# Keys and values projected from the raw columns, scale and bias applied behind the projection

**Profiler page.** One profiled execution on the slowest core, in us unless ns is written; L12 is line 12 of the kernel. 1 busy time (PEld: TensorE's weight loads), 2 busy tenths in 40 slices (PEclk: granted clock), 3 DMA queues, 4 the chain that ended last, 5 costly groups with the idle time before them and its releaser, 6 DMA issues.

```text
span 90.5 us, 1739 instructions; the slowest of 8 cores (87.1 to 90.5 us)
## 1 busy us (share of the span) xinstructions
PE 73.9 (82%) x680; PEld 57.0 (63%) x680; DVE 58.9 (65%) x132; ACT 41.4 (46%) x80; POOL 42.3 (47%) x43
## 2 busy tenths in 40 slices
PE   5757006997999989997899796999939899989970
PEld 5555005885999867886689584877714537864530
DVE  0042650357969997699999997999997867010061
ACT  0501040229469367954479165285423806265400
POOL 2018044033508610899999999899940024000000
PEclk9999955555599999999999999999999999999999
DMA  1998989993000000000000000000000000000003
GB/s 22 240 244 171 175 135 339 405 326 164 0 4 7 0 0 0 7 0 0 0 0 11 0 0 0 0 7 4 0 0 7 0 0 0 0 0 0 0 0 120
DMA packets 2696, 5.40 MB, mean 60 GB/s; under 512 B 360, under 2 KB 880, under 8 KB 2560
## 3 DMA queue, kind: packets, MB, share of 16 engines
q1 hardware_dynamic: 2320, 5.06, 20.1%
q10 hardware_dynamic: 336, 0.20, 1.1%
q0 software_dynamic: 32, 0.03, 0.1%
HBM read 5.02 MB, written 0.27 MB: 58 GB/s over the span
## 4 chain that ended last, share of the span: by engine, by line
DVE 41%; PE 29%; DMA 14%; SPq 4%; ACT 3%; issue 3%; POOL 2%; POOLq 1%; DVEq 0%
DMA xT<-in_xcol 14%; DVE hb L797 7%; DVE ksq L718 5%; DVE xln L696 5%; PE ps L1248 4%; DVE qphi L751 4%; DVE ksum L811 3%; DVE sc L689 3%; PE ps L964 3%; PE ps L936 2%; DVE xs L708 2%; PE ps L1175 2%; DVE ks L712 2%; PE ps L1242 2%; PE ps L1264 2%
## 5 line engine op out<-in xcount | busy, mean ns | idle before, releaser
L936 PE MATMUL ps<-xT,tokw 128*128 128x256 f32 x16 | 6.4, 536 | 7.3 <-DMA xT<-in_xcol 7.3
L529 ACT ACTIVATE kphi<-ps 128x1024 f32<-128x1024 f32 (+1 forms) x9 | 9.2, 1024 | 6.5 <-PE ps L1049 5.2
L417 POOL TENSOR_TENSOR rs<-vw,mhalf 128x2 f32<-128x2 f32 (+1 forms) x5 | 3.4, 671 | 17.5 <-DVE vw L684 17.5
L412 POOL TENSOR_TENSOR ksum<-ksum,kphi 128x1024 f32<-128x1024 f32 x4 | 10.2, 2550 | 0.0
L936 PEld LDWEIGHTS ps<-xT,tokw 128*128 128x128 f32 x16 | 3.7, 256 | 8.5 <-DMA xT<-in_xcol 6.2
L1039 PE MATMUL ps<-quad,ks 64*128 64x256 f32 (+1 forms) x108 | 8.5, 290 | 0.0
L388 POOL TENSOR_TENSOR vs<-vs 128x256 f32<-128x256 f32 (+1 forms) x8 | 7.6, 945 | 0.4
L1039 PEld LDWEIGHTS ps<-quad,ks 64*128 64x128 f32 (+1 forms) x108 | 6.8, 176 | 1.2 <-issue 0.6
L696 DVE TENSOR_SCALAR xln<-xh,mv,sc 128x256 f32<-128x256 f32 (+1 forms) x9 | 7.2, 846 | 0.1
L1109 PE MATMUL ps<-idle 128*128 128x128 f32 x34 | 6.4, 337 | 1.0 <-POOL idle L354 1.0
L1049 PE MATMUL ps<-quad,ksq 64*128 64x256 f32 (+1 forms) x72 | 5.9, 283 | 1.2 <-DVE ksq L718 1.2
(11 more groups left out here) (136 smaller groups left out, 188.6 us busy)
## 6 DMA issues: line engine op xcount, KB each, us to landing
restw<-in_rest_w SPq DMA_DIRECT2D x1, 1220.0 KB, 11.9
xT<-in_xcol SPq DMA_DIRECT2D x4, 256.0 KB, 8.0
xh<-in_xrow SPq DMA_DIRECT2D x4, 256.0 KB, 7.4
outw<-in_out_w SPq DMA_DIRECT2D x1, 384.0 KB, 11.1
keyw<-in_key_w SPq DMA_DIRECT2D x1, 259.0 KB, 7.7
valw<-in_val_w SPq DMA_DIRECT2D x1, 256.0 KB, 10.9
orfw<-in_orf_w SPq DMA_DIRECT2D x1, 256.0 KB, 11.8
qryw<-in_qry_w SPq DMA_DIRECT2D x1, 256.0 KB, 10.5
```

The source lines that it names most:

```text
L412: nc.gpsimd.tensor_tensor(ksum[0:r, :], a, b, ALU.add).then_inc(ksum_ready, 2 if g == 1 else 1)
L529: nc.scalar.activation(by_half, ps[0:r, b:b + 2, :].rearrange("p u (k m) -> p u k m", k=KD), ACT.Exp).then_inc(phi_ready, 1)
L936: ins = nc.tensor.matmul(ps[:, H_BANK[c], 0:n], w1[:, k, :], x[:, k, :], start=k == 0, stop=k == KD - 1)
```

**Starting point.**

| | before |
|---|---|
| median of 3 runs | 92.53 us (92.1 to 93.92) |
| the profiled execution: its time, its span | 92.33 us, 90.5 us |
| TensorE busy (matmuls) | 73.9 us (82%) |
| VectorE busy | 58.9 us (65%) |
| ScalarE busy | 41.4 us (46%) |
| GpSimd busy | 42.3 us (47%) |
| loads: read from HBM | 5.02 MB |
| chain that ended last | VectorE 41%, TensorE 29%, DMA 14%, queue of SyncE 4%, ScalarE 3% |

**Task.**

```python
def _layernorm(x, axis=-1, eps=1e-05): ...                       # (x - mean) / sqrt(var + eps)

# token weights: softmax over an axis of length 1, then out = x * weight
h = tanh(x @ W1 + b1); energy = h @ W2 + b2
out = (x * softmax(energy)).sum(axis=1)
h = concatenate([out, one_hot(x_txt) @ w], axis=1)               # (2, 1056, 256)
# attention on xn = _layernorm(h), 16 heads of 16
phi(y) = (exp(y @ orf.T / 16**0.25 - |y|^2 / (2 * sqrt(16))) + 1e-6) / sqrt(64)
q, k, v = xn @ Wq.T + bq, xn @ Wk.T + bk, xn @ Wv.T + bv
num = phi(q) @ (phi(k).T @ v);  den = phi(q) @ sum(phi(k))
h = h + (num / den) @ Wo.T + bo
# low-rank feed-forward on _layernorm(h)
h = h + gelu(_layernorm(h) @ U1 @ V1 + b1) @ U2 @ V2 + b2
```

**Patch.** Per chunk, before, the rows are normalised first, turned, split and projected. After it, the projection starts from the raw transposed columns: the mean over the input features is taken out of the key, value and query weights (a matmul with a matrix of 1/256, and a subtraction), each tile gets keys and values in one product of 512 columns, row-major, and VectorE applies the token's scale and adds the bias as it leaves PSUM. Keys are turned after that; the square and the high half are taken from the turned keys by ScalarE, the low half by VectorE, and the low half of the squares by GpSimd. Tiles 0 and 1, the queries and the text are projected in full precision, the other tiles from split raw columns. The biases are spread over the partitions by a matmul with ones. The key sums are four matmuls with a block of ones per tile, in the bank of the key-value sums. Epsilons of the queries move to GpSimd, and the order of loads and of all lists changes.

```diff
-            load_rows(OWN)
-            sp.dma_start(keyw[:], key_w).then_inc(key_in, 16)
+            sp.dma_start(orfw[:], orf_w).then_inc(orf_in, 16)
             load_cols(2)
-            sp.dma_start(valw[:], val_w).then_inc(val_in, 16)
+            sp.dma_start(qryw[:], qry_w).then_inc(qry_in, 16)
             load_cols(3)
...
+            sp.dma_start(kvw[:], kv_w).then_inc(kv_in, 16)
             load_cols(0)
...
# GpSimd
+            def weights_lo():
+                nc.gpsimd.tensor_tensor(wkv2[:, 1], wkv[:], wkv2[:, 0].bitcast(F32), ALU.subtract).then_inc(w_lo_ready, 1)
+            def x_lo(c):
+                nc.gpsimd.tensor_tensor(xs[:, c % 2, 1], halves(xT_chunk(c)), xs[:, c % 2, 0].bitcast(F32), ALU.subtract).then_inc(x_lo_ready, 1)
+            def squares_lo(e):
+                    ins = nc.gpsimd.tensor_tensor(ksq[:, e % 2, 1], sqk[:, e % 2], ksq[:, e % 2, 0].bitcast(F32), ALU.subtract)
+            def query_eps(s):
+                nc.gpsimd.tensor_scalar(qphi[:, query_pairs(s), 0:N2], qphi[:, query_pairs(s), 0:N2], KERNEL_EPS, None, ALU.add).then_inc(qphi_ready, 1)
-            def sum_k(g):
-                nc.gpsimd.tensor_tensor(ksum[0:r, :], a, b, ALU.add).then_inc(ksum_ready, 2 if g == 1 else 1)
...
# ScalarE
+            def evacuate(e):
+                act.wait_ge(turned, T_OF[e] + 1)
+                nc.scalar.activation(raw, turned_chunk(), ACT.Square).then_inc(sq_ready, 1)
+                nc.scalar.activation(square, raw, ACT.Copy).then_inc(sq_hi_ready, 1)
+                nc.scalar.activation(high, turned_chunk(), ACT.Copy).then_inc(hi_ready, 1)
...
# VectorE
+            def centre():
+                dve.wait_ge(kv_in, 16)
+                dve.wait_ge(mean_done, 1)
+                for k in range(KD):
+                    nc.vector.tensor_tensor(wkv[:, k, :], wkv_raw[:, k, :], ps[:, MEAN_BANK[0], 0:2 * D], ALU.subtract).then_inc(centred, 1)
-            def normalise(c):
-                    ins = nc.vector.tensor_scalar(xln[0:r, c % 2, t, :], xh[0:r, g, :], mv[0:r, g, 0:1], sc[0:r, g:g + 1],
-                                                  ALU.subtract, ALU.mult)
+            def project(e):
+                    ins = nc.vector.scalar_tensor_tensor(out=kvt[:, g, :], in0=ps[:, bank, 0:2 * D], scalar=sc[:, g:g + 1], in1=bkv,
+                                                         op0=ALU.mult, op1=ALU.add)
+            def turned_lo(e):
+                    ins = nc.vector.tensor_tensor(ks[:, e % 2, 1], turned_chunk(), ks[:, e % 2, 0].bitcast(F32), ALU.subtract)
-                nc.vector.tensor_tensor(ksum[0:r, :], ksum[0:r, :], kphi[0:r, slot(g)].rearrange("p k m -> p (k m)"), ALU.add).then_inc(ksum_late_ready, 1)
...
# TensorE
+            def mean_of(raw, dst):
+                for k in range(KD):
+                    ins = nc.tensor.matmul(dst, avg[:], raw[:, k, :], start=k == 0, stop=k == KD - 1)
+            def project_exact(g, k):
+                ins = nc.tensor.matmul(ps[:, proj_bank(e), 0:2 * D], halves(xT_chunk(CHUNK_OF[g]))[:, k, tile_cols(g)], wkv[:, k, :],
+                                       start=k == 0, stop=k == KD - 1)
+            def project(g):
+                for k in range(KD):
+                    ins = mm3(ps[:, proj_bank(e), 0:2 * D], lambda i: xs[:, c % 2, i, k, tile_cols(g)], lambda i: wkv2[:, i, k, :], k == 0, k == KD - 1)
+            def turn(g):
+                for hh in range(KD):
+                    ins = nc.tensor.transpose(turned_chunk()[:, hh, tile_cols(g)], kvt[:, g, hh * P:(hh + 1) * P], idn[:])
...
+            def sums(g):
...
+                for j in range(PPH):
+                    ins = nc.tensor.matmul(halves(ps[BLK * j:BLK * (j + 1), SUM_BANK, KD * P:2 * KD * P]), ones[0:r, 0:BLK],
+                                           kphi[0:r, slot(g), :, j * P:(j + 1) * P],
+                                           start=False, stop=g == SUMS[-1], tile_position=(0, BLK * j), skip_group_check=True)
...
+            mean_of(wkv_raw, ps[:, MEAN_BANK[0], 0:2 * D])
             hidden(0)
+            project_exact(0, 0)
             energies(0)
+            project_exact(0, 1)
+            project_exact(1, 0)
+            project_exact(1, 1)
             hidden(1)
+            energies(1)
+            project(2)
+            turn(0)
+            turn(1)
+            turn_txt()
             hidden(2)
+            mean_of(wq_raw, ps[:, MEAN_BANK[1], D:2 * D])
+            project(3)
             hidden(3)
+            score(0)
...
+            turn(6)
+            turn(7)
             qproj(0)
             qproj(1)
             qproj(2)
+            sums(8)
+            score(6)
+            score(7)
+            sums(6)
+            qproj(3)
+            sums(7)
```

More of the change, by code:

```diff
@@ L38 @@
 NORM_EPS = 1e-5
-CHUNK_TILES = [[0, 1], [2, 3], [4, 5, 8], [6, 7]]
+CHUNK_TILES = [[0, 1], [2, 3], [4, 5], [6, 7]]
 CHUNKS = len(CHUNK_TILES)
 OWN = 2
-TXT_TILE = CHUNK_TILES[OWN][-1]
-OWN_TILES = CHUNK_TILES[OWN]
-G = TXT_TILE + 1
+NI = IMG // P
+TXT_TILE = NI
+G = NI + 1
 CHUNK_OF = {g: c for c, tiles in enumerate(CHUNK_TILES) for g in tiles}
[L48 to L55, removed]
+ROWS = [P] * NI + [TXT]
+CHUNK = IMG // CHUNKS
 ROWS2 = [P, P, OWN_TXT]
+OWN_TILES = CHUNK_TILES[OWN] + [TXT_TILE]
 TILES2 = len(ROWS2)
@@ L207, in build @@
         ps = ctx.enter_context(nc.psum_tensor("ps", [P, 8, 512], F32))
[L208 to L221, removed]
+        T_BANK, SUM_BANK, S_BANK = 2, 3, 4
+        BIAS_BANK, MEAN_BANK, H_BANK = [4, 5, 6], [7, 6], [4, 5, 6, 7]
+        E_BANK = [3, 5, 7]
@@ L243, in build @@
[L243 to L248, removed]
+        txt_turned, xTt_ready = sem("txt_turned"), sem("xTt_ready")
@@ L249, in build @@
+        proj_done, proj_ready = sem("proj_done"), sem("proj_ready")
+        turned, sq_ready, sq_hi_ready, sq_lo_ready, hi_ready, lo_ready = (sem(n) for n in (
+            "turned", "sq_ready", "sq_hi_ready", "sq_lo_ready", "hi_ready", "lo_ready"))
+        scores_done, phi_ready, qphi_ready = sem("scores_done"), sem("phi_ready"), sem("qphi_ready")
+        kv_done, vsum_ready, vsum_placed = sem("kv_done"), sem("vsum_ready"), sem("vsum_placed")
+        hb_ready = sem("hb_ready")
         kvm_ready, kvT_turned = sem("kvm_ready"), sem("kvT_turned")
@@ L265, in tile_cols @@
         def tile_cols(g):
-            at = sum(ROWS[h] for h in CHUNK_TILES[CHUNK_OF[g]] if h < g)
-            return slice(at, at + ROWS[g])
+            at = P * (g % 2)
+            return slice(at, at + P)
         def own_cols(t):
@@ L272, in img_cols, with energy_at @@
         def img_cols(c):
[L273 to L277, removed]
+            return slice(c * CHUNK, (c + 1) * CHUNK)
         def group_cols(i):
-            tiles = group_tiles(i)
-            return slice(IMG_OF[tiles[0]], IMG_OF[tiles[-1]] + 1)
+            return slice(CHUNK_TILES[TOKEN_GROUPS[i][0]][0], CHUNK_TILES[TOKEN_GROUPS[i][-1]][-1] + 1)
         def chunk_cols(c):
-            return slice(IMG_CHUNK[c][0], IMG_CHUNK[c][-1] + 1)
+            return slice(CHUNK_TILES[c][0], CHUNK_TILES[c][-1] + 1)
+        def energy_at(i):
+            cols = group_cols(i)
+            return ps[:, E_BANK[i], E_AT + cols.start:E_AT + cols.stop]
         TXT_COL = slice(TXT_TILE, TXT_TILE + 1)
[L290 to L302, removed]
         def slot(g):
@@ L390, in place_vsum @@
+                nc.gpsimd.tensor_tensor(vsum[0:r, :], a, b, ALU.add).then_inc(vsum_ready, 1)
             def place_vsum():
@@ L434, in _ @@
-            for g in range(1, POOL_SUMS):
-                sum_k(g)
-                sum_v(g)
-            for g in range(POOL_SUMS, G):
-                sum_v(g)
-            place_vsum()
-            pool.wait_ge(rest_in, 16)
-            nc.gpsimd.tensor_copy(v1[:, 0], v1_raw).then_inc(v1_hi, 1)
-            split_lo(v1, v1_raw, v1_hi, v1_ready)
+            rstd(1, chunk_cols(1))
+            squares_lo(0)
+            rstd(2, TXT_COL)
+            x_lo(2)
+            rstd(3, chunk_cols(2))
@@ new lines, in _ @@
+            sum_v(1)
+            squares_lo(1)
+            rstd(4, chunk_cols(3))
+            sum_v(2)
+            sum_v(3)
+            x_lo(3)
+            squares_lo(2)
+            sum_v(4)
+            squares_lo("txt")
+            sum_v(5)
+            sum_v(8)
+            squares_lo("q")
+            sum_v(6)
+            sum_v(7)
+            place_vsum()
+            squares_lo(3)
+            query_eps(0)
+            query_eps(1)
+            query_eps(2)
+            pool.wait_ge(v1_hi, 1)
@@ L535, in exp_q @@
                 nc.scalar.activation(qphi[:, query_pairs(s), 0:N2], ps[:, b:b + 2, 0:N2], ACT.Exp).then_inc(phi_ready, 1)
-            def split_hi(w, raw, loaded, done):
-                act.wait_ge(loaded, 16)
-                nc.scalar.activation(w[:, 0], raw, ACT.Copy).then_inc(done, 1)
+            spread_bias(0)
+            spread_bias(1)
+            spread_bias(2)
+            act.wait_ge(tok_in, 16)
             hidden(0)
```

(198 more changed lines are left out.)

643 lines of the change are left out of this document (234 added, 409 removed).

**Estimate beforehand.** VectorE was taken to bound the middle, with TensorE next. Earlier start 4 us, shorter waits 3 and added TensorE work -2.5 gave 4.5 us off the turn of the sums at 67.83 us; predicted 88.0 us, between 84.0 and 93.0.

**Effect.** New time over old: 1.092, so slower.

The changed kernel takes 100.98 us (median of 4 runs, 100.93 to 101.23) against 92.83 us before in the same runs: a ratio of 1.092, 95% interval 1.082 to 1.103. It is slower by 9%; the forecast was 88.0 us and faster. The ratio is taken over the executions in which neither die was slowed, so it differs a little from the quotient of the two medians.

A forecast was written before the change was run, and what follows sets the result against it.

The forecast's parts named there:

- VectorE sets the pace in the middle and is relieved by 7 us or more: From 45 to 65 us: VectorE bounds, loses 14.1 us, gains 6.9 us; TensorE comes next, so most can't be had.
- The projection ahead of the hidden layer's results starts the kernel 4 us earlier: At the start: two tiles projected from raw columns before the hidden layer whose columns land at 17.24 us; 4 us gained.
- Shorter waits in the middle give 3 us: In the middle of the kernel: shorter waits, put at 3 us gained before the sums are turned at 67.83 us.
- The added TensorE work costs 2.5 us: On TensorE: key sums add 36 matmuls of 256 columns, 2.9 us, less 0.6 for the old block; put at -2.5.
- Behind the turned sums little changes: After the point at 67.83 us where the sums are turned: little change claimed, no size given.
- The other side: Rival: TensorE the real limit, key path no faster, added work on its queue in full; about 95 us; chance slower 0.15.

**Why the prediction was wrong.**

The main causes of the loss, 8.2 us between the medians (100.98 and 92.83), are two. The first is the order of ScalarE's list near 60 us. Moving two items in it gave back 4.0 us (96.95 us): in the changed kernel a 1.04 us copy of feed-forward weights and the evacuation of the last keys stood ahead of the first query exponential, TensorE waited 2.17 us for it, and on the slowest core the granted clock was then 0.50 from 64 to 70 us, that is 1.2 GHz where it had been 2.4. The rest is the start. With that list in order, three edits together brought 93.84 us: the bias matmuls left out, the hidden layer's weights asked for first, and the wait for the bias rows taken off TensorE. With the exponential of the second token-weight logits moved ahead of the first keys as well, it was 93.12 us. These last two kernels lack all biases but those of the hidden layers, so they show where the time was and are no finished kernels.

In the kernel before and in the five variants that have ScalarE's list in order and all key sums, the time is the start of the first scores plus 63.9 us (before) or 64.4 to 64.6 us (the variants): 28.64 and 92.53 before, then 32.51 and 96.95, 33.16 and 97.77, 32.20 and 96.82, 29.27 and 93.84, 28.71 and 93.12.

- *VectorE sets the pace in the middle and is relieved by 7 us or more.* Right that it is relieved, and too cautious: its busy time fell from 58.9 to 38.9 us. It made the kernel no faster, as TensorE, busy for 35.2 of 39.2 us in that stretch before, had only about 4 us of waits to lose. With ScalarE's list in order TensorE waits there for 1.9 us and is busy for 37.9, so the stretch from the first scores to the last turned sums is 39.8 us.
- *The projection ahead of the hidden layer's results starts the kernel 4 us earlier.* This is the step that failed. The first product of keys and values did start early, at 13.75 in place of 21.51 us, but its evacuation needs the token's scale, and that hangs on the first hidden layer; it came at 21.22 us. The first scores came 3.4 us later, at 32.01 in place of 28.64 us. The forecast looked at the load that the old start waited for, and not at what the new list puts ahead of the hidden layer on TensorE: bias matmuls (4.56 us), idle matmuls (2.01) and means (3.41), so that the first hidden layer starts at 12.6 us in place of 5.5. The forecast gave the bias matmuls and the means no price at all. From the first hidden layer to the first scores the changed kernel does take less, 19.4 in place of 23.2 us, so the 4 us that were put on the start are nearly there; the 7.1 us by which the hidden layer comes later outweigh them. Nor were the loads free: with the bias matmuls alone left out (98.50 us), TensorE waited 3.80 us for the hidden layer's weights, third in their queue.
- *Shorter waits in the middle give 3 us.* Wrong as the change stood: a new wait came in, 2.17 us behind ScalarE, that the lists of the two engines in the changed kernel would have shown. The third query projection needs the first query exponential, and ScalarE had two things ahead of it. Its price doubled by the clock, about 3 us between cores 2 and 3 (96.0 and 99.2 us), which have the same wait. With the list in order the waits did get shorter, by 2.1 us.
- *The added TensorE work costs 2.5 us.* In the middle TensorE is busy for 2.7 us more with ScalarE's list in order, which agrees, but partly by luck: the key sums were 0.43 us a tile, 3.9 us for nine, where 2.9 was put. Their work is not their cost either: with the list in order and the biases left out, taking away eight of the nine went with a middle shorter by 1.8 us (38.0 against 39.8 us), for 3.4 us of matmuls. What the sum lacked was the work at the start, told above.
- *Behind the turned sums little changes.* Right: 22.7 us before, 22.9 us after.
- *The other side.* The rival named put 95 us on TensorE as the real limit, with all added work on its queue and a key path that feeds it no sooner. It was the nearer one: in the middle TensorE is the busy engine (37.9 of 39.8 us with the list in order), and that kernel took 96.95 us. It lacked the bias matmuls, the new wait and the clock, and the full-precision projections which it counted run in the main while VectorE works on statistics and the first logits (13.65 to 17.8 us).

VectorE and GpSimd get in each other's way at the start too. VectorE's last step of the first logits, on two columns, takes 2.07 us from 15.66 us on where its later twin takes 0.16, and it ends with the GpSimd split of the weights, which runs from 15.37 for 2.34 us. The Trainium skill (SBUF — State Buffer, section "SBUF: two separate sides") says that a VectorE operation with two SBUF inputs and a GpSimd operation that reads SBUF share ports by an exclusive lock, and the later one blocks for the whole instruction; by that rule the later one should end at about the end of the earlier one, and it does (17.73 and 17.71 us). The kernel before had such delays as well (the token scales of 128x2 took 1.29 and 1.24 us on its chain, 1.10 and 1.18 after). No run took this one away, and the kernel of 93.12 us still has it (2.07 us from 13.23 us on), so it isn't counted as a cause; what it costs is not shown.

What stays open: the bias matmuls' own share of the start was not taken apart from that of the load order and the row wait (leaving them out alone gave 2.5 us). The idle matmuls and the means stayed in every kernel. Whether other orders of loads would start the means sooner was not tried, and no kernel with a short start and all its biases was measured.

**What to carry to other kernels.**

When a change moves work from a bounding engine to the one that comes next, price the second engine's whole list from its first instruction on, the setup matmuls that no one calls work included; idle time at the start is only free for what the first consumer does not stand behind. A product that can start early gains nothing while the scale for its evacuation is late. In a list that runs in order, a copy that is needed late must not stand ahead of an exponential that another engine needs now: for each wait, read what the releasing engine did just before it. Here a wait of TensorE cost itself and, on some cores, the clock behind it.

**What the runs showed of the hardware.**

- A TensorE wait of 2.17 us at 61.5 us was followed by a granted clock of 0.50 (1.2 GHz) from 64 to 70 us on core 3, while cores 2, 5 and 6 with the same wait stayed at 1.00; the spans differ by 3 us.
- The mean matmuls of the changed kernel are slow at 9.38 us though the granted clock of 0 to 12 us stands at 1.00: each of the four 128x512 f32 rows takes 0.85 us (3.41 us in all), while such rows take 0.47 us from 15 us on (2.82 us for 6, L904). Where the bias matmuls were left out, the same four rows took 1.98 us in one kernel and 3.78 us in another. What decides it, no run here shows.
- A VectorE operation of 128x256 with two SBUF inputs (hb) took 1,828 ns before, while GpSimd was busy all the time, and 478 ns after, with no GpSimd operation beside it.
- Small loads are not quick ones: the 5 KB of bias rows landed 2.5 us after their issue when first on ScalarE's queue (with only ScalarE's late list reordered) and 6.9 us after it when third, behind the 129.5 KB of the hidden layer's weights.
